# Router logits by one fp32 product, down products by tokens, and another opening for batch 0, in an attention and mixture-of-experts kernel

## The edit

- Logits: `xte` copies the turned, normed tokens from PSUM as fp32, and one fp32 product a tile with the plain gate weights replaces four f32r products of high and low parts. The parts of the tokens (`xhe`, `xle`), which the up products use, are made from that copy, and the logits don't wait for them.
- Down: each unit does four products with 128 tokens of `H` as weights, where one product had `wdown` as weights and 512 tokens streaming. The sums stand by tokens, so ScalarE's copy (`devac`) and TensorE's four transposes (`yT`) are gone, and `fin` reads the sums.
- Opening: in batch 0 half of the stores of Q and K are issued from ScalarE's queue; the split of the up weights (`whigh`, `wlow`) is due at 25 us in the plan; ScalarE runs an Exp of one column, and TensorE 30 products of zeros, before their first wait for data.
- The planner's constants for due times, costs and row changes are others, so the order on every engine is computed anew.

```diff
+WARM = 30
...
-        put(("kst", b), "sp", 3.9, ("ksplit", b, 1), later(old("kld", b - 1), 4.5))
+        put(("kst", b), "sp", 3.9 if b else 2.0, ("ksplit", b, 1), later(old("kld", b - 1), 5.0))
+        if b == 0:
+            put(("kst_odd", b), "act", 2.0, ("ksplit", b, 1))
...
-                     ("rstd2", "pool", 1.05), ("apply2", "dve", 1.04), ("xT", "pe", 0.44), ("xhe", "act", 0.48),
-                     ("xle", "dve", 0.6), ("logits", "pe", 1.76, ("wlow", 0)), ("sco", "act", 0.2, old("weights", b - 1, w)),
+                     ("rstd2", "pool", 1.05), ("apply2", "dve", 1.04), ("xT", "pe", 0.44),
+                     ("xte", "act", 0.48), ("logits", "pe", 0.9), ("sco", "act", 0.2, old("weights", b - 1, w)),
...
+            put(("xhe", b, w), "act", 0.5, (("xte", b, w), 0.13))
+            put(("xle", b, w), "dve", 0.6, (("xhe", b, w), 0.24))
...
-            put(("devac", b, w), "act", 0.48, (("dn", b, NCH * (w + 1) - 1), 0.24), later(old("yst", b - 1, w), 2.5))
-            put(("yT", b, w), "pe", 0.44, ("devac", b, w))
-            put(("fin", b, w), "dve", 0.6, ("yT", b, w))
+            put(("fin", b, w), "dve", 0.6, ("dn", b, NCH * (w + 1) - 1), later(old("yst", b - 1, w), 2.5))
...
-SWITCH, STAY = 0.09, 4.9
-STARTUP, PERIOD = 40.0, 103.4
-OFF = {"att0": -46.6, "att1": 49.2, "ffn0": 109.3, "ffn1": 163.9, "prep": -51.0, "post": -32.9, "max": -44.2}
-UNIT_T = 3.8
+SWITCH, STAY = 0.09, 22.0
+STARTUP, PERIOD = 40.0, 107.5
+OFF = {"att0": -65.2, "att1": 54.7, "ffn0": 104.6, "ffn1": 155.5, "prep": -51.7, "post": -9.1, "max": -51.9}
+UNIT_T = 2.7
...
+    if kind in ("whigh", "wlow"):
+        return 25.0
...
+            act.wait_ge(s_init, 2)
+            act.activation(first[:, :], zeros[:, 0:1], ACT.Exp)
             act.wait_ge(s_init, 7)
...
+                elif kind == "kst_odd":
+                    act.wait_ge(s_ksplit, 1)
+                    store_pieces(act, Kd, Kparts, K_PIECES, s_kd, (1,))
+                elif kind == "qst_odd":
+                    w = k[0]
+                    act.wait_ge(s_qsplit, w + 1)
+                    store_pieces(act, Qd[w], Qparts[:, :, window(w)], Q_PIECES, s_qd[w], (1,))
...
+                elif kind == "xte":
+                    act.wait_ge(s_xt, N("xT", b, *k))
+                    act.activation(XT[:, window(k[0])], single("xT", b, *k), ACT.Copy).then_inc(s_xte, 1)
...
-                    pe.wait_ge(s_xl, N("xle", b, w))
+                    pe.wait_ge(s_xte, N("xte", b, w))
                     for i in range(WT):
                         t0 = P * (WT * w + i)
-                        four = [(xa, wa) for xa in (XH, XL) for wa in (WGH, WGL)]
-                        for n, (xa, wa) in enumerate(four):
-                            ins = pe.matmul(bank[:, NE * i:NE * i + NE], xa[:, t0:t0 + P], wa[:, :],
-                                            start=(n == 0), stop=(n == 3), skip_group_check=True)
+                        ins = pe.matmul(bank[:, NE * i:NE * i + NE], XT[:, t0:t0 + P], wgate[:, :], start=True, stop=True)
...
-                else:
-                    pe.wait_ge(s_dev, N("devac", b, w))
-                    turn(bank, lambda i: OT[:, w, P * i:P * i + P]).then_inc(s_yt, 1)
...
-                pe.matmul(dsum, wdown[:, CHUNKS[n], :], H[:, m % NHB, :], start=(n == 0), stop=(n == NCH - 1)).then_inc(s_dn, 1)
-
+                for i in range(WT):
+                    ins = pe.matmul(dsum[:, P * i:P * i + P], H[:, m % NHB, P * i:P * i + P], wdown[:, CHUNKS[n], :],
+                                    start=(n == 0 and i == 0), stop=(n == NCH - 1), skip_group_check=True)
+                ins.then_inc(s_dn, 1)
+
+            pe.wait_ge(s_init, 2)
+            for _ in range(WARM):
+                pe.matmul(ring[:, 0, 0:P], zeros[:, 0:P], zeros[:, 0:P], start=True, stop=True)
...
-                    dve.wait_ge(s_yt, N("yT", b, w))
-                    dve.tensor_tensor(Y[:, w, :, :], single("yT", b, w).rearrange("p (i c) -> p i c", i=WT),
+                    dve.wait_ge(s_dn, N("dn", b, NCH * (w + 1) - 1))
+                    if b:
+                        dve.wait_ge(s_out[w], 16 * b)
+                    dve.tensor_tensor(Y[:, w, :, :], dsum.rearrange("p (i c) -> p i c", i=WT),
                                       X1[:, tiles(w), :], ALU.add).then_inc(s_fin, 1)
```

More of the change, by code:

```diff
@@ L128 @@
 LAG = {"pe": 0.24, "dve": 0.16, "act": 0.17, "pool": 0.15, "sp": 0.15}
-ON = {"act": ("evac", "expa", "oevac", "et", "aTe", "xhe", "sco", "relu", "sq", "cTe", "devac", "whigh"),
-      "pe": ("fill", "max", "mT", "exp", "pv", "oT", "aT", "proj", "xT", "logits", "up", "dn", "cT", "yT"),
+ON = {"act": ("evac", "expa", "oevac", "et", "kst_odd", "qst_odd", "aTe", "xte", "xhe", "sco", "relu", "sq", "cTe", "whigh"),
+      "pe": ("fill", "max", "mT", "exp", "pv", "oT", "aT", "proj", "xT", "logits", "up", "dn", "cT"),
       "pool": ("rstd1", "had", "split", "tailw", "ao", "rstd2", "parts"),
@@ L155, in work @@
         for h in range(2):
-            put(("stats1", b, h), "dve", 0.8, (("xload", b), 3.5))
+            put(("stats1", b, h), "dve", 0.8, (("xload", b), 5.0 if b else 3.5))
         put(("aggr1", b), "dve", 0.85, ("stats1", b, 1))
@@ L177, in work @@
         put(("prod", b), "dve", 1.17, ("evac", b, "v"), ("tails", b, 0), ("qsplit", b, 1, 1))
-        put(("kst", b), "sp", 3.9, ("ksplit", b, 1), later(old("kld", b - 1), 4.5))
-        put(("kld", b), "sp", 0.7, (("kst", b), 1.9), old2("expa", b - 2, 1, NG - 1, len(EXP_UNITS[1]) - 1))
+        put(("kst", b), "sp", 3.9 if b else 2.0, ("ksplit", b, 1), later(old("kld", b - 1), 5.0))
+        if b == 0:
+            put(("kst_odd", b), "act", 2.0, ("ksplit", b, 1))
+        put(("kld", b), "sp", 0.7, (("kst", b), 1.9), None if b else (("kst_odd", b), 1.9), old2("expa", b - 2, 1, NG - 1, len(EXP_UNITS[1]) - 1))
         for w in range(NW):
-            put(("qst", b, w), "sp", 3.9, ("qsplit", b, w, 1), later(old("qld", b - 1, w), 4.5))
-            put(("qld", b, w), "sp", 0.7, (("qst", b, w), 1.9), old("expa", b - 1, w, NG - 1, len(EXP_UNITS[w]) - 1))
+            put(("qst", b, w), "sp", 3.9 if b else 2.0, ("qsplit", b, w, 1), later(old("qld", b - 1, w), 5.0))
+            if b == 0:
+                put(("qst_odd", b, w), "act", 2.0, ("qsplit", b, w, 1))
+            put(("qld", b, w), "sp", 0.7, (("qst", b, w), 1.9), None if b else (("qst_odd", b, w), 1.9), old("expa", b - 1, w, NG - 1, len(EXP_UNITS[w]) - 1))
         put(("xres", b), "sp", 0.45, old("x1", b - 1, 1))
@@ L190, in work @@
                     parts, cols = regions(w, n)
-                    put(("max", b, w, g, n), "pe", max(0.11 + 0.06 * (len(parts) - 1), cols * 0.42e-3) + 0.027 * len(parts), (("kld", b), 4.5),
-                        (("qld", b, w), 4.5))
+                    put(("max", b, w, g, n), "pe", max(0.11 + 0.06 * (len(parts) - 1), cols * 0.42e-3) + 0.027 * len(parts), (("kld", b), 5.0),
+                        (("qld", b, w), 5.0))
                     put(("red", b, w, g, n), "dve", 0.08 * len(parts) + 2 * cols * 1.04e-3, (("max", b, w, g, n), 0.24))
@@ L201, in work @@
                     back = pv_number(b, w, g, step_of_exp(w, n)) - NPT
-                    put(("exp", b, w, g, n), "pe", 0.23 + (0.11 * nh // 2 if c // 2 == w else 0), (("rows", b, w, g), 1.2),
+                    put(("exp", b, w, g, n), "pe", 0.23 + (0.11 * nh // 2 if c // 2 == w else 0), (("rows", b, w, g), 1.5),
                         ("pv", back // PVN) + PVS[back % PVN] if back >= 0 else ("wlow", 0))
@@ L217, in work @@
                      ("ao", "pool", 2.4, ("tailw", b, w)), ("aT", "pe", 0.44),
-                     ("aTe", "act", 0.48), ("proj", "pe", 0.89, (("xres", b), 5.0), old("fin", b - 1, w)),
+                     ("aTe", "act", 0.48, old("xle", b - 1, w)), ("proj", "pe", 0.89, (("xres", b), 5.0), old("fin", b - 1, w)),
                      ("x1", "dve", 0.6), ("stats2", "dve", 0.88), ("aggr2", "dve", 0.5),
-                     ("rstd2", "pool", 1.05), ("apply2", "dve", 1.04), ("xT", "pe", 0.44), ("xhe", "act", 0.48),
-                     ("xle", "dve", 0.6), ("logits", "pe", 1.76, ("wlow", 0)), ("sco", "act", 0.2, old("weights", b - 1, w)),
+                     ("rstd2", "pool", 1.05), ("apply2", "dve", 1.04), ("xT", "pe", 0.44),
+                     ("xte", "act", 0.48), ("logits", "pe", 0.9), ("sco", "act", 0.2, old("weights", b - 1, w)),
                      ("score", "dve", 1.58), ("pairs", "dve", 1.85), ("groups", "dve", 1.15), ("groups2", "dve", 1.0, old("cT", b - 1, w)),
@@ L243, in work @@
             put(("dn", b, u), "pe", 0.87, ("sq" if is_shared(u) else "had", b, u),
-                (("devac", b, 0) if w else ("devac", b - 1, 1)) if first else None)
+                (("fin", b, 0) if w else ("fin", b - 1, 1)) if first else None)
         for w in range(NW):
-            put(("devac", b, w), "act", 0.48, (("dn", b, NCH * (w + 1) - 1), 0.24), later(old("yst", b - 1, w), 2.5))
```

(75 more changed lines are left out.)

## The program it belongs to

```python
# attention, 16 heads of 8 channels; K, V: sums over blocks of 4, 8, ... 1024 tokens
logits = einsum('bhtd,bhsd->bhts', q, K) * scale     # masked to blocks that have ended
tail   = sum(q * K_tail, -1) * scale                 # the running block of at most 4 tokens
att    = softmax(concat([logits, tail]))
x = x + (einsum('bhts,bhsd->bhtd', att[..., :-1], V) + att[..., -1:] * V_tail) @ W_proj.T
# mixture of experts on the normed x
scores  = sigmoid(x @ gate_w.T)                      # 32 experts; fp32 logits
combine = scores of the top 6 among the best 4 of 8 groups (scores + e_bias), normed, times 2.5
h   = square(relu(einsum('th,eih->tei', x, up_w))) * combine[:, :, None]
out = einsum('tei,ehi->th', h, down_w) + square(relu(x @ shared_up_w.T)) @ shared_down_w.T
x = x + out
```

## Baseline

| what | value |
|---|---|
| time, median of 3 runs (lowest, highest) | 650.69 us (650.59, 652.74) |
| the profiled execution: time, span | 650.5 us, 648.4 us |
| TensorE products (PE) busy | 560.4 us, 86% |
| TensorE weight loads (PEld) busy | 271.1 us, 42% |
| VectorE (DVE), ScalarE (ACT), GpSimd (POOL) busy | 380.3, 380.4, 282.1 us |
| chain that ended last, by engine | PE 58%, DVE 17%, SP queue 9%, DMA 6% |
| mean granted clock of TensorE | 0.93 |

### Its profile

How to read it: one execution, slowest core, us unless ns; L and a number is a source line. 1 busy time by engine, 2 the same in 40 slices (tenths; PEclk the granted TensorE clock), 3 DMA queues, 4 the chain that set the end, 5 groups by cost and what they waited for, 6 DMA issues and landing times.

```text
span 648.4 us, 10506 instructions
## 1 busy us (share of the span) xinstructions
PE 560.4 (86%) x3568; PEld 271.1 (42%) x3568; DVE 380.3 (59%) x935; ACT 380.4 (59%) x543; POOL 282.1 (44%) x403
## 2 busy tenths in 40 slices
PE   1434778888897999889999979999998999999997
PEld 1132123243343435345445334544445434566553
DVE  2626876966878583677756991765767703605400
ACT  1310136674654686467675568677666698675764
POOL 2400303702622573335535662436436424565675
PEclk9755579898997998979999989999999999999999
DMA  6484000184320208605214049334205222234352
GB/s 154 132 210 86 1 3 3 45 208 129 83 68 25 79 4 226 178 35 129 75 50 136 31 126 211 104 85 105 75 27 162 71 67 82 85 114 144 102 175 87
DMA packets 49337, 63.45 MB, mean 98 GB/s; under 512 B 8484, under 2 KB 30788, under 8 KB 48004
## 3 DMA queue, kind: packets, MB, share of 16 engines
q1 hardware_dynamic: 49284, 62.78, 35.7%
HBM read 50.31 MB, written 12.06 MB: 96 GB/s over the span
## 4 chain that ended last, share of the span: by engine, by line
PE 58%; DVE 17%; SPq 9%; DMA 6%; issue 4%; ACT 3%; POOL 2%; POOLq 0%; DVEq 0%; ACTq 0%
PE sums_ps L1060 16%; PE ring L1048 13%; PE sums_ps L992 9%; DVE MXR L1162 6%; SPq L598 6%; PE ring L975 4%; PE ring L953 3%; DMA XP<-in_x_dram 3%; PE ring L913 2%; PE ring L970 2%; PE ring L999 2%; PE ring L1027 2%; PE ring L947 2%; DMA WB<-combine 2%; DMA QA<-MB 1%
## 5 line engine op out<-in xcount | busy, mean ns | idle before, releaser
L727 POOL TENSOR_TENSOR H<-RV,WB 128x512 f32<-128x512 f32 x128 | 164.2, 1295 | 164.5 <-ACT RV L830 130.1
L819 ACT ACTIVATE PT<-ring 128x1024 f32<-128x1024 f32 x160 | 158.5, 1022 | 96.5 <-PE ring L975 95.8
L1162 DVE TENSOR_REDUCE MXR<-ring 128x4 f32<-128x1024 f32 (+2 forms) x192 | 176.0, 952 | 61.3 <-PE ring L953 58.3
L1060 PE MATMUL sums_ps<-H,wdown 128*128 128x512 f32 x288 | 149.4, 616 | 1.4 <-POOL H L727 1.1
L877 ACT ACTIVATE RV<-ring 128x512 f32<-128x512 f32 x144 | 85.5, 594 | 74.8 <-PE ring L1048 72.8
L992 PE MATMUL sums_ps<-PT,VA 128*32 128x512 f32 (+1 forms) x768 | 91.7, 560 | 0.0
L1048 PE MATMUL ring<-XH,WUH 128*128 128x512 f32 x144 | 80.8, 561 | 2.4 <-DVE MB L1273 1.7
L830 ACT ACTIVATE RV<-RV 128x512 f32<-128x512 f32 x128 | 80.6, 630 | 3.7
L975 PE MATMUL ring<-QA,KA 54*128 54x512 bf16 (+1 forms) x384 | 61.7, 359 | 8.3 <-DMA QA<-MB 5.0
L1060 PEld LDWEIGHTS sums_ps<-H,wdown 128*128 128x128 f32 x288 | 48.8, 189 | 38.1 <-issue 25.3
L953 PE MATMUL ring<-KA,QA 51*128 51x256 bf16 (+7 forms) x512 | 61.9, 308 | 0.0
(11 more groups left out here) (128 smaller groups left out, 660.6 us busy)
## 6 DMA issues: line engine op xcount, KB each, us to landing
WB<-combine SPq DMA_DIRECT2D x256, 128.0 KB, 2.9
QA<-q_parts SPq DMA_DIRECT2D x16, 384.0 KB, 6.3
q_parts<-Qparts SPq DMA_DIRECT2D x16, 192.0 KB, 3.9
KA<-k_parts SPq DMA_DIRECT2D x8, 384.0 KB, 5.7
XP<-in_x_dram SPq DMA_DIRECT2D x4, 512.0 KB, 6.1
X<-in_x_dram SPq DMA_DIRECT2D x4, 512.0 KB, 4.9
q_parts<-Qparts SPq DMA_DIRECT2D x16, 128.0 KB, 3.6
out_dram<-OT SPq DMA_DIRECT2D x8, 256.0 KB, 2.4
```

Source lines behind the costliest of these rows:

```text
L727: pool.tensor_tensor(H[:, m % NHB, :], RV[:, m % NRV, :], WB[:, r % NWB, :], ALU.mult).then_inc(s_had, 1)
L819: act.activation(dst, src, ACT.Exp, scale=SCALE).then_inc(s_expa, 1)
L1060: pe.matmul(dsum, wdown[:, CHUNKS[n], :], H[:, m % NHB, :], start=(n == 0), stop=(n == NCH - 1)).then_inc(s_dn, 1)
L1162: ins = dve.reduce_max(MXR[:, g, i, :, q0:q0 + nq], pair("max", b, w, g, n)[:, :, at:at + ns * nq].rearrange("p e (q s) -> p e q s", s=ns) ...
```

## Timing with the edit

Faster: a run takes 3.6% less time than it did.

The changed kernel takes 626.89 us (625.0 to 632.55, median of four runs), the kernel before beside it 650.86 us: a ratio of 0.964, 95% interval 0.9576 to 0.9704. That is 24 us, where 13 were forecast. The profiled execution took 627.05 us, its span is 625.3 us. The ratios in this document leave out three slow runs: one of the kernel before (1316.34 us) and two of the four with the down products as before (638.13 and 637.06 us).

What follows compares the result with a forecast made beforehand. TensorE was taken to bound most of the kernel, a chain through VectorE, stores and transfers the opening. The sum 6.7 + 5 + 1 - 5.8 + 6, about 13 us, led from 650.7 to 637.5 us, range 622 to 649.

Steps and rivals of the forecast that it cites:

- The order is computed anew; I give it nothing.: Order of all work on every engine: counted as 0 us in the sum, only widening the range.
- Logits, 6.7 us forecast: TensorE-bound part: half as many logits records take about 0.85 us instead of 1.69, saving 6.7 us over eight windows.
- Down products by tokens, 5.8 us lost: TensorE-bound part: four weights instead of one cost 0.04 us for each of 144 units, 5.8 us lost.
- turns and copy, 5 and 1 us won: Behind the down sums: four transposes of 0.63 us vanish, about 5 us; ScalarE's copy in the last window, under a microsecond.
- Opening, 6 us forecast: Before attention: up-weight split leaves the chain, two queues share stores; Q and K loads issued 7 us earlier, counted 6 us.
- The split's 2.48 us: Opening, VectorE: splitting the up weights, 2.48 us, leaves the chain before attention.
- The way to end slower: Down products: weights from fresh hidden tiles don't hide, 0.2 us for each of 144 units, 29 us, about 661 us; slower 0.09.

## Looking back

### Why the prediction came out on the right side and too small

**Main cause of the measured gain.** The gain needs the new work and the order that was planned for it together; neither gives much alone. With the new work in an order by the planner's old values the kernel took 0.9964 of the time before, a gain of 2.3 us; with the new values on the old work 0.9921, 5.1 us; with both 0.964, 23.4 us. The two gains alone add to 7.5 us, so some 16 us come only from the pair. With one planner constant set back, the look-ahead (how far ahead ScalarE, VectorE, GpSimd and the queue may look for a more urgent piece), 16.5 us of the gain were lost with the same work (0.9893).

The profiles show where. In the changed kernel the last reduction of attention's maxima ends when it did before (514.0 against 514.6 us), but 47 of 144 expert units are left behind it instead of 58, and the rest takes 111.2 instead of 133.8 us. The new work in the old order reaches that point at 511.9 us with 57 units left and then needs 135.5 us. The old work in the new order has 45 left, but reaches it only at 532.1 us (then 109.6). With the look-ahead set back it is 533.8 us (then 109.6). So the order moves expert units in among attention, and of these kernels only the new work in its own order does so without delaying attention.

In the old order the same products kept TensorE busy for 568.0 instead of 550.2 us and idle for 79.4 instead of 75.1 us. By the mean granted clock, 0.920 against 0.932, up to 9.5 us of the longer busy time is an estimate of more time at the lower clock; some 8 us more are an estimate for changes of the row layout (393 in that planned order against 306, at 0.09 us). Which of the many waits that an order moves made each microsecond is not shown, nor what values searched for the old work would have given.

**"The order is computed anew; I give it nothing."** This is the step that failed: the forecast gave the new order no microseconds. The terms of its sum make 12.9 us (637.8 us, where 637.5 was given), the kernel gained 24; the missing 11 us come with the order on the new work. That the time lay in the forecast's range is owed to its width, not to a term. The end of the two orders by the planner's own estimates, 573.9 us before and 546.8 us after, could have been read beforehand as a sign. It is no price: for the new work in the old order it gives 559.0 us, 15 us less than before, where 2.3 were measured.

**Fewer changes of the row layout**, the steps between products that use 128, 64 or 32 rows of the array by the planner's count, were the first guess for what the order gives. It fell as a cause by itself. The changed kernel's order has 306 of them, the one before 388 (counted in the planned orders). With the planner's cost of such a change alone set back there are 402 and the ratio is 0.9667, within the interval of the changed kernel. The changes cost an estimated 0.09 us each, but the order that has more of them waits 8.4 us less. An up product takes 0.90 us behind products with V, which the profile lists with 128*32, and 0.70 us behind down products with 128*128. The Trainium skill, page "TensorEngine Tiling (Array Packing)", section "Key Properties", says that a change of tiling mode drains TensorE; the trace agrees, with these 0.20 us.

**Logits, 6.7 us forecast.** Right in mechanism and about right in size. Half as many products for the router's logits were to save half of their time. A window's logits take 1.01 us where they took 1.69 to 1.89 in windows at full clock, and over all eight windows they keep TensorE busy for 8.77 instead of 16.56 us, 7.8 us less. With each of these products done twice, the kernel took 9.2 us more, with an uncertainty of several microseconds.

**Down products by tokens, 5.8 us lost, and turns and copy, 5 and 1 us won.** Four products a unit with tokens as weights were to cost a little, and the copy and turns behind them to fall away. Right, as far as two runs tell: a unit takes 0.89 instead of 0.86 us (4.3 us over 144), and with the old products, copy and turns put back into the new order the ratio is 0.9642 against 0.9640, with an interval of some 4 us to either side. The loads of fresh hidden tiles hide behind streaming: weight loads rose from 271.1 to 356.3 us without showing in the time.

**Opening, 6 us forecast.** The first Exp of attention starts 3.2 us earlier (71.27 against 74.44 us). With one queue for the stores, no zeros and no early Exp, the kernel took 4.3 us more, with intervals that overlap. But the stated mechanism was wrong where it counts: the forecast took two queues for the stores, and the split of the up weights out of the chain, for the gain. It had the loads of Q and K issued 7 us earlier. The first loads of K were (31.02 against 37.87), but those of Q, which come behind them, only 1.5 us (41.75 against 43.23), since the stores of Q took 8.05 us to land with the DMA engines at a share of 0.83. With one queue that share was 0.86, and from K's parts to batch 1's load it took 16.2 us against 16.6 with two. The split's 2.48 us were mis-sized too: K's stores were issued meanwhile, and the queue then waited only 0.90 us for Q's; with the split out of the chain but the rest undone, the first Exp starts at 74.69 us. What the rows show as earned came from the 30 products of zeros and the early Exp, which the forecast didn't price: turns 1.95 to 1.08 us, the first two products of Q, K and V 3.80 to 2.00 us, and 1.28 us less ahead of the first copy. No run has one of these parts alone.

**The way to end slower**, loads of fresh weights that don't hide and cost 0.2 us a unit, did not occur; 0.03 us a unit was measured.

### What to carry to other kernels

Where one engine is busy for 88% and a planner orders everything, price a change by that engine's busy plus idle time, and re-plan with the work: here the new work in the old order gave a tenth of the gain. Look also at how much work is left when the longest chain ends (58 units against 47 here). A value of the planner that looks like the cause (row changes) can be paid for elsewhere (waits), so read busy and idle time together. Before splitting issues over two queues, look at the share of the DMA engines: here it was 0.86 with one queue and 0.83 with two, and the last stores landed no sooner after their data were ready.

### What the runs showed of the hardware

Products of zeros ahead of the first real data nearly halve the time of the first products: the eight records of the first turns take 1.08 instead of 1.95 us, the first four of Q, K and V 2.00 instead of 3.80 us in the chain. The ratios, 1.8 and 1.9, are near that of the two levels, 2.4 and 1.2 GHz, yet the windows view gives a granted clock of 1.00 from 12 to 20 us with and without the zeros; so in these first microseconds the durations tell the level, and that column doesn't. The Trainium skill, page "TensorE: Matmul & The Clock Gate", section "What's actually happening", says that the throttled state is the default and activity releases it; the turns and products here agree, 1.95 and 3.80 us without the zeros and 1.08 and 2.00 us behind them.

An fp32 product with only 32 columns is not cheap by its columns: eight records take 1.01 us, 0.13 each, where a down product's eight records of 128 columns take 0.89 us, 0.11 each.
